# A decoder layer on one core: row scores of the attention by head groups, beside the attention and the output projection

## The edit

Row scores are formed in units within a group of four heads, two PSUM banks in turn (6 and 7), as many heads to a bank as fit. 20 of 48 pieces of work of a batch come beside the output projection of the batch before, 28 beside `attend`. The negated maxima are split before the transpose, and go to the query stack group by group. The normalisation is divided: ACT copies the output and makes the high part, POOL multiplies and makes the low part, DVE inverts the sums. In the rotation ACT makes the high part and POOL the low one. ACT divides the rows of x and forms h3. The tanh and the norms after the attention of a batch go to other places in the next; the Newton steps of two norms are done in one. The clearing of `disp` is issued by ACT.

```diff
+UNITS = [(0, 0, 4), (1, 0, 2), (1, 2, 2)] + [(t, h, 1) for t in (2, 3) for h in range(REP)]
+NU = len(UNITS)
+def row_work():
+    order = []
+    for g in range(KVH):
+        for k in range(NU):
+            order.append((g, k))
+            if g and k == 1:
+                order.append((g - 1, NU))
+    return order + [(KVH - 1, NU)]
+ROWS = row_work()
+LEAD = 20
+BESIDE_OUT = [range(0, 5), range(5, 11), range(11, 14), range(14, LEAD)]
...
+assert LEAD + 28 == len(ROWS) == KVH * (NU + 1)
...
         @block.sync
-            sp.wait_ge(zero_ok, 1)
-            with sp.Fori(0, RT) as i:
-                sp.dma_start(disp[bass.ds(i * P, P), :], zero).then_inc(zeroed, 16)
...
         @block.gpsimd
+            def scale_values(b, c):
+                pool.wait_ge(oc_ok, KVH * b + (c + 1))
+                pool.wait_ge(ri_ok, KVH * b + (c + 1))
+                pool.tensor_tensor(osb, osb, rinv, ALU.mult).then_inc(om_ok, 1)
+            def low_values(b, c):
+                pool.wait_ge(ohi_ok, KVH * b + (c + 1))
+                pool.tensor_tensor(oT_lo[:, c, :], osb, oT_hi[:, c, :], ALU.subtract).then_inc(oTp_ok, 1)
...
         @block.scalar
+            for t in range(NT):
+                divide_x(0, t)
+            for t in range(NT):
+                high_rows(0, t)
+            a.wait_ge(zero_ok, 1)
+            with a.Fori(0, RT) as i:
+                a.dma_start(disp[bass.ds(i * P, P), :], zero).then_inc(zeroed, 16)
+            rope(0)
...
         @block.vector
+            def row_maxima(b, i):
+                g, k = ROWS[i]
+                if k == NU:
+                    return
+                t, h, n = UNITS[k]
+                w = P * (t + 1)
+                v.wait_ge(row_ok, KVH * NU * b + (NU * g + k + 1))
+                v.tensor_reduce(m[:, g, t, h:h + n],
+                                ps[:, 7 - i % 2, 0:n * w].rearrange("p (h w) -> p h w", h=n),
+                                AX.X, ALU.max).then_inc(m_ok, 1)
...
             def batch(b):
-                maxima(b)
+                for i in range(LEAD, LEAD + 12):
+                    row_maxima(b, i)
+                    if has(b, 1) and 6 <= i - LEAD < 10:
+                        ins = x_stat(b + 1, i - LEAD - 6)
...
                 context(b)
+                if has(b, -1):
+                    x3_post(b - 1)
+                for t in range(NT):
+                    add_output(b, t)
+                    if has(b, 1):
+                        for i in BESIDE_OUT[t]:
+                            row_maxima(b + 1, i)
...
         @block.tensor
+            def row_scores(b, i):
+                g, k = ROWS[i]
+                bank = 7 - i % 2
+                if i < 2:
+                    pe.wait_ge(v_ok, 2 * b + (i + 1))
+                elif ROWS[i - 2][1] == NU:
+                    pe.wait_ge(nm_ok, KVH * b + (ROWS[i - 2][0] + 1))
+                else:
+                    pe.wait_ge(m_ok, KVH * NU * b + (NU * ROWS[i - 2][0] + ROWS[i - 2][1] + 1))
...
+                for q in range(QUADS):
+                    c, j = q // NT, q % NT
+                    transposed_scores(2 * q)
+                    transposed_scores(2 * q + 1)
+                    for i in BESIDE[(c, j, 0)]:
+                        row_scores(b, i)
                     if q >= 1:
                         products(q - 1)
+                    for i in BESIDE[(c, j, 1)]:
+                        row_scores(b, i)
...
             def batch(b):
-                row_scores(b)
+                attend(b)
                 if has(b, 1):
                     project(b + 1)
-                attend(b)
+                transpose_context(b)
+                if has(b, 1):
+                    project_values(b + 1)
                 context(b)
-                output(b)
+                for t in range(NT):
+                    output(b, t)
+                    if has(b, 1):
+                        for i in BESIDE_OUT[t]:
+                            row_scores(b + 1, i)
```

More of the change, by code:

```diff
@@ L140, in decoder_kernel @@
         lnB = take("w", 4)
+        nmx = take("w", 4)
+        nm3 = take("w", 4)
         bx_sb = take("w", 2)
@@ L176, in decoder_kernel @@
         sh = take("a", T)
[L177 to L183, removed]
+        sumT = take("a", T)
+        rinv = take("a", T)
+        osb = take("a", T)
+        r16 = take("a", 16)
+        zero = x3s[:, 0, :]
+        nmS = take16("a", T)
         ps = stack.enter_context(nc.psum_tensor("ps", [P, 8, 512], F32))
@@ L568, in add_bias, with select @@
                     pool.tensor_tensor(xr[:, t, :], xr[:, t, :], bo_sb, ALU.add).then_inc(xrb_ok, 1)
-            def select(b):
-                for u in range(PAIRS):
+            def select(b, c, first, last):
+                for u in range(8 * c + first, 8 * c + last):
                     wait_apart(pool, p_ok, PAIRS * b + u + 1, pool_waits)
@@ L601, in batch @@
             def batch(b):
+                select(b, 0, 0, 8)
+                for c in range(1, KVH):
+                    select(b, c, 0, 4)
+                    scale_values(b, c - 1)
+                    select(b, c, 4, 8)
+                    low_values(b, c - 1)
+                scale_values(b, KVH - 1)
+                low_values(b, KVH - 1)
                 if has(b, 1):
-                    rope_cos(b + 1)
-                select(b)
+                    rope(b + 1)
                 add_bias(b)
@@ L650, in _, with divide_x @@
         def _(a):
[L651 to L656, removed]
+            def divide_x(b, t):
+                a.wait_ge(xln_ok, b + 1)
+                a.activation(xb[:, t, :], xb[:, t, :], ACT.Identity, bias=nmx[:, t:t + 1], scale=nw[:, 3, t:t + 1])\
+                    .then_inc(xn_ok, 1)
@@ L657, in project, with high_rows, rope @@
+            def high_rows(b, t):
+                if t == 0:
+                    a.wait_ge(proj_ok, 7 * b)
+                a.wait_ge(xt_ok, NT * b + t + 1)
+                a.activation(xhi[:, :, t * P:(t + 1) * P], ps[:, XT_BANK[t], :].rearrange("p (k t) -> p k t", k=KC),
+                             ACT.Copy).then_inc(xhi_ok, 1)
+            def rope(b):
                 if static(b) and b == 0:
                     a.wait_ge(par_in, 16 * NPAR)
[L659 to L664, removed]
@@ L666, in context @@
-            def context(b):
+                a.wait_ge(kst_in, 16 * 3 * KVH * b)
+                for part in range(2):
+                    a.wait_ge(qst_in[part], 16 * 3 * REP * b)
+                for k in range(6):
+                    if k < 5:
+                        a.wait_ge(proj_ok, 7 * b + k + 1)
+                        a.wait_ge(rot_ok, 5 * b + max(0, k - 1))
+                        a.activation(qb[:, k % 2, :], ps[:, PROJ_BANK[k], :], ACT.Identity,
+                                     bias=bqk_sb[:, CHUNK[k]:CHUNK[k] + 1], scale=1.0 / WSCALE).then_inc(qb_ok, 1)
+                    if k >= 1:
+                        a.wait_ge(rot_ok, 5 * b + k)
+                        a.activation(qk_hi[:, CHUNK[k - 1], :], t1[:, (k - 1) % 2, :], ACT.Copy).then_inc(rhi_ok, 1)
@@ L673, in context @@
                 if static(b) and b == 0:
-                    a.wait_ge(wo_ok, 1)
+                    a.wait_ge(zeroed, 16 * RT)
                 for t in range(NT):
[L676 to L681, removed]
@@ L683, in exps @@
-            def exps(b):
-                for u in range(PAIRS):
-                    n = T - P * (u // 2 % NT)
[L686 to L693, removed]
+                    a.activation(x3s[:, t, :], ctxT, ACT.Tanh, bias=sib[:, t:t + 1], scale=0.5).then_inc(th_ok, 1)
@@ L694, in exps @@
+            def exps(b, c, first, last):
+                for u in range(8 * c + first, 8 * c + last):
+                    n = T - P * (u // 2 % NT)
+                    a.wait_ge(pair_ok, PAIRS * b + u + 1)
+                    if static(b) and b == 0 and u < 4:
+                        a.wait_ge(wo_ok, 1)
+                    elif u >= 4:
+                        a.wait_ge(pv_ok, QUADS * b + (u - 2) // 2)
+                    else:
+                        a.wait_ge(pv_ok, QUADS * b)
                     a.activation(pT[:, u % 4, :, 0:n], ps[:, 2 * (u % 2):2 * (u % 2) + 2, 0:n], ACT.Exp, scale=SC)\
@@ L756, in batch @@
+                exps(b, 3, 6, 8)
+                high_values(b, 2)
+                copy_values(b, 3)
+                if has(b, 1):
+                    high_rows(b + 1, 2)
+                    high_rows(b + 1, 3)
+                high_values(b, 3)
+                if has(b, 1):
+                    rope(b + 1)
+                copy_context(b)
+                copy_sj(b)
+                if has(b, 1):
                     for half in range(2):
@@ L944, in context @@
+                v.wait_ge(rc_ok, KVH * b + (c + 1))
+                v.transpose(rinv, r16.unsqueeze(2).to_broadcast([P, T // DK, DK])).then_inc(ri_ok, 1)
             def context(b):
@@ new lines, in x2_aggr, with x2_post @@
+            def x2_aggr(b, last):
```

(120 more changed lines are left out.)

498 lines of the change are left out of this document (254 added, 244 removed).

## The program it belongs to

```python
x = x + attn(layernorm(x))                    # x: (4, 512, 512) float32
x = x + xattn(ctx, layernorm(x))              # 0.6 * sigmoid(si + sj + b) + 0.4 * adj
x = x + ffn(layernorm(x))                     # 8 experts, top 2, and a shared expert

def attn(x):                                  # 16 heads of 32, 4 key/value heads, causal
    Q, K, V = x @ wq + bq, x @ wk + bk, x @ wv + bv
    Q, K = rope(Q, K)                         # K, V: each used by a group of 4 heads
    s = where(causal, -inf, einsum('bhtd,bhTd->bhtT', Q, K))
    return einsum('bhtT,bhTd->bhtd', softmax(s / sqrt(32)), V) @ o_w + o_b
```

## The kernel as it stood

| | before |
|---|---|
| three runs, median | 913.5 us |
| the profiled execution | 917.29 us, span 915.6 us |
| busy: PE, DVE, ACT, POOL | 724.2, 559.8, 290.2, 210.7 us |
| mean granted TensorE clock | 0.908 of full speed |
| first row scores, end of the last output projection | about 53 us, 456 us |

### Its profile

How to read it: one execution, slowest core, us unless ns; L and a number is a source line. 1 busy time by engine, 2 the same in 40 slices (tenths; PEclk the granted TensorE clock), 3 DMA queues, 4 the chain that set the end, 5 groups by cost and what they waited for, 6 DMA issues and landing times.

```text
span 915.6 us, 15064 instructions
## 1 busy us (share of the span) xinstructions
PE 724.2 (79%) x5010; PEld 398.0 (43%) x5011; DVE 559.8 (61%) x1100; ACT 290.2 (32%) x450; POOL 210.7 (23%) x259
## 2 busy tenths in 40 slices
PE   3567895788866888869843756589999999999895
PEld 2344332443333523413342433356666666665562
DVE  6997747979989797758476855622222222222386
ACT  3202454025530265126222534413333233232220
POOL 0201454014540244414200385000000000000364
PEclk9879998889979998979975897789999999999997
DMA  7199005010370013502514399612222212222598
GB/s 258 41 322 357 6 10 165 23 47 13 99 223 1 2 53 100 182 1 94 179 52 137 123 390 371 233 42 78 92 74 86 91 69 92 82 78 93 185 339 292
DMA packets 64193, 118.54 MB, mean 129 GB/s; under 512 B 7824, under 2 KB 18960, under 8 KB 64144
## 3 DMA queue, kind: packets, MB, share of 16 engines
q1 hardware_dynamic: 51520, 79.47, 26.1%
q0 software_dynamic: 7040, 25.69, 7.9%
q10 hardware_dynamic: 5584, 12.72, 4.1%
HBM read 66.34 MB, written 43.52 MB: 120 GB/s over the span
## 4 chain that ended last, share of the span: by engine, by line
PE 54%; DVE 28%; DMA 7%; ACT 5%; issue 4%; POOL 1%; SPq 1%; ACTq 0%; DVEq 0%; POOLq 0%
PE ps L1440 20%; PE ps L1453 10%; DVE W L922 9%; PE ps L1323 7%; DMA stage<-in_w 4%; PE ps L1358 4%; PE ps L1335 3%; PE ps L1422 2%; ACT W L694 2%; PE ps L1468 2%; DVE W L901 1%; DVE arena L890 1%; PE ps L1231 1%; DVE W L849 1%; PE ps L1249 1%
## 5 line engine op out<-in xcount | busy, mean ns | idle before, releaser
L1440 PE MATMUL ps<-W,arena 128*128 (+1 forms) x1320 | 214.5, 321 | 30.7 <-DVE arena L1153 30.7
L1440 PEld LDWEIGHTS ps<-W,arena 128*128 128x128 f16 x1320 | 131.2, 100 | 112.6 <-DVE arena L1153 30.2
L1173 DVE SCALAR_TENSOR_TENSOR arena<-ps,arena 128x352 f32<-128x352 f32 x55 | 28.9, 525 | 205.6 <-ACT arena L798 205.6
L1453 PE MATMUL ps<-W,arena 128*128 (+3 forms) x495 | 118.3, 384 | 7.7 <-DVE arena L1195 6.3
L1293 PE MATMUL ps<-arena,W 96*128 96x128 f16 (+3 forms) x256 | 67.0, 327 | 50.6 <-DVE arena L953 19.1
L694 ACT ACTIVATE W<-ps 128x1024 f32<-128x1024 f32 (+3 forms) x128 | 81.8, 705 | 60.7 <-PE ps L1335 60.6
L922 DVE TENSOR_REDUCE W<-ps 128x2 f32<-128x256 f32 (+3 forms) x128 | 96.2, 817 | 1.7 <-PE ps L1295 1.6
L1323 PE MATMUL ps<-W 128*32 128x128 f32 (+3 forms) x1024 | 83.9, 445 | 2.3 <-POOL W L575 2.2
L640 POOL DMA_INDIRECT W<-yd,arena x16 | 15.3, 955 | 303.9 <-DMA yd<-arena 285.1
L798 ACT ACTIVATE arena<-ps 128x352 f32<-128x352 f32 x55 | 25.5, 464 | 186.5 <-PE ps L1440 175.1
L575 POOL TENSOR_SCALAR_AFFINE_SELECT W<-W 128x256 f32<-128x256 f32 x128 | 59.0, 468 | 102.2 <-ACT W L694 100.5
(11 more groups left out here) (150 smaller groups left out, 993.2 us busy)
## 6 DMA issues: line engine op xcount, KB each, us to landing
disp<-arena SPq DMA_DIRECT2D x39, 256.0 KB, 5.6
arena<-disp SPq DMA_DIRECT2D x39, 256.0 KB, 2.6
yd<-arena SPq DMA_DIRECT2D x39, 256.0 KB, 2.0
stage<-in_w ACTq DMA_DIRECT2D x10, 704.0 KB, 8.1
W<-W SPq DMA_DIRECT2D x48, 128.0 KB, 2.6
stage<-in_w POOLq DMA_DIRECT2D x4, 1408.0 KB, 6.8
W<-in_x SPq DMA_DIRECT2D x4, 1024.0 KB, 5.4
arena<-in_x SPq DMA_DIRECT2D x4, 1024.0 KB, 6.0
```

The lines of the kernel that those rows point to most:

```text
L1440: ins = pe.matmul(ps[:, 1 + 2 * k + g, 0:FF], left[:, k, c, :], w_cols(off, part * W1N + c * 2 * FF + g * FF, FF), start=(n == 0), stop=(n ...
L1453: ins = pe.matmul(ps[:, 6, :], left[0:r, k, c, :], w_cols(off, 2 * W1N + part * W2N + c * D, D, r), start=(n == 0), stop=(n == 8))
```

## A guess before measuring

Phases in sequence, the first paced by DVE's row maxima, were taken to bound the kernel. Terms -66 (three periods), -23, +14, +20 (clearing) and +6 (router) gave about -49: 865 us, 836 to 895.

## Measured

The kernel now needs 3.1% more time.

The change made the kernel slower: 941.48 us (938.39 to 946.34) against 913.5, a ratio of 1.0311 (95% interval 1.0253 to 1.0369). 865 us had been forecast.

A forecast was written before the change was run, and what follows sets the result against it.

The forecast's parts named there:

- The issues on ACT: Clearing the dispatch buffer, 39 DMA issues, from ACT's queue ahead of the first rotation: 27 us charged, 7 given back.
- The length of a period: One batch of the attention stage: 83 to 85 us for 106.1, 22 less, three times over, 66.
- Projection and rotation: This phase of each batch, less of which is left on DVE, was put at about 18 us.
- The attention: Each head group, 8.27 us before, takes 11 with its share of 28 pieces beside it; 44 for the four.
- The output: Output projection with the other 20 pieces beside it and x3's small steps: 21 us, bounded by DVE.
- What interleaving is worth: Row maxima, 20.94, 20.86 and 23.53 us in the chain of waits, go beside PE's attention and output projection work.
- The last batch and the first pieces: The last batch loses its own maxima, 23 us less; the first batch's 20 leading pieces in the open give 14 back.
- The sentence on the slower side: PE waits at two banks, 0.5 us over 192 pieces, full issues, POOL stretching DVE: near 930 us; slower 0.05.

## Afterwards

### Why the prediction was wrong

The kernel became slower for two reasons that the runs show. First, 39 DMA issues that clear the dispatch buffer moved into ACT's queue ahead of its first eviction, where they take 29.6 us; given back to SP in three parts, the kernel takes 919.9 us instead of 941.5. Second, the gain that should have paid for it didn't come: a period of the attention stage (one batch) takes 105.4 us, and took 106.1 before. The forecast was 83 to 85.

- **The issues on ACT: right.** The prediction charged 27 us for them and gave 7 back; the first row scores came 21.7 us later, and 21.6 us came back with the issues on SP.
- **The length of a period: the step that failed.** It was put at 44 us for the attention, 18 for projection and rotation, and 21 for the output. These measured 49.3, 30.1 and 26.0. Over three periods that is 64 of the 76 us between forecast and measurement; the last batch and the first pieces, below, make up the rest.
- **Projection and rotation, 30.1 for 18: the largest miss.** The prediction took 18 us because less is left on DVE when work moves to ACT and POOL; that would fit the old stage of 24 us without its five casts of 1.20, and the rest at its old durations, though the prediction doesn't show its working. But DVE's step of the rotation takes 3.90 us in the mean, as it did before (3.89 to 4.07), with less in it. POOL now has two products in a step where it had one. The one that it had fell beside DVE's cast, which it stretched to 1.20 us; the two fall beside the sine product and the addition. DVE's sine product takes 1.03 to 1.38 us and most of its additions 1.47, where both take 0.69 without POOL. With POOL's part of the rotation left out the step takes 2.82 us, the stage 26.0 and the kernel 925.3. Of the other 8 us, two pieces of work that the prediction doesn't name at this place are seen: the context's sums, 3.8 us at a granted clock of 0.50 when the rotation is over, and x3's statistics (for the norm ahead of the router) between DVE's steps, 0.69 us each. What they cost the kernel isn't shown: with the sums put ahead of the values, and POOL's long runs held off DVE's small steps, it took 939.8 us.
- **The attention, 49.3 for 44.** 4.4 us of the excess of 5.3 went with one wait, which stands in two of the four head groups at 1.41 us: ACT's copy of the negated maxima stood behind exponentials whose scores PE had yet to form, while PE stood still for the bank that this copy frees. With the copy two exponentials earlier the attention takes 44.9 us and the kernel 919.7. The prediction goes by the busy time of the engines, and the order of ACT's queue in the attention has no place in it. Cutting DVE's maxima to 8 columns, in contrast, took only 1.4 us from the attention.
- **The output, 26.0 for 21.** It had been put at 21 as bounded by DVE, but DVE is busy for only 17.1 of the 26.0. PE and DVE take turns: 12 products, then pieces of which PE can form two ahead. With four banks for the pieces and a granted clock of 0.98 instead of 0.86 it takes 21.4. At equal clock the banks are worth 1.9 us (21.4 for 23.3, at 0.98) to 3.2 (22.8 for 26.0, at 0.86), the clock 1.4 to 2.7. Why the clock stood at 0.86 in some kernels and at 0.98 in others, with the same products in this stage, stays open: the copy alone and the banks alone had 0.98, both together 0.86.
- **What interleaving is worth.** The pieces in their new form take 35.2 us a batch when they stand alone, and cost 22.9 beside attention and output. So at most 12 us are hidden (the pieces alone ran at a granted clock of 0.57); but the maxima's phase that they replace was only 24 us. As far as it can be worked out, the prediction set the 24 us against an extra cost of 11 and 9 (44 less 33 for the attention, and 21 less 12 for the output). That cost measured 9.1 and 13.8, against an attention that was itself slower: 40.2 us without any piece, at a granted clock of 0.92, where the old one took about 34 at 1.00.
- **The last batch and the first pieces.** Less 23 had been forecast for the last batch and plus 14 for the 20 leading pieces in the open. The last batch fell from 82.6 to 68.4 us, 14 less, and its attention still carries 28 pieces (48.1 us); the leading pieces took 17.3, at a granted clock of 0.50 behind a wait of PE of 9.8 us.

The sentence on the slower side named waits at two banks, the 33 us of issues in full and POOL's stretch of DVE, with 930 us. The waits and the stretch did occur; the issues cost 21.7 us net, not 33. But 930 doesn't follow from its own figures: 192 waits of 0.5 us are 96, which on the forecast of 865 makes 961 before anything else is added. With the maxima cut to 8 columns the kernel took 28 us less, so the waits for them cost about that, not 96. That 930 lies near the measured time is therefore partly luck. The chance of this side, 0.05, was far too low.

A part of the change's idea holds: with the issues on SP, the earlier copy and four banks the kernel takes 889.7 us, a ratio of 0.973 (0.9701 to 0.9759) to the kernel before. A period then takes 98.2 us, still 14 above the forecast.

### What to carry to other kernels

Before work is moved to an engine that is said to have time, read what its queue holds in front of the next thing that others wait for: 39 issues in ACT's queue cost 21.6 us, and one copy two exponentials too late cost 21.8, a part of it through the clock of a later stage. A duration that a DVE operation had while no POOL operation ran beside it can't be used for a place where POOL will work beside it. And when row work is spread beside other products, price its new form by itself first: here it cost 35 us, at a low granted clock, where the old form took 24, and the 12 us that interleaving hid at most only made up for that.

### What the runs showed of the hardware

- Products and additions of two SBUF tensors (128x512) on DVE take 0.69 us alone and took 1.03 to 1.47 beside POOL's operations. Some operations with one SBUF input are stretched too: the cast of the kernel before took 1.20 instead of 0.43. A step of 128x4 elements that takes 0.16 took 5.44 beside a POOL operation of 5.51. The kernel before has such steps as well: beside POOL's low parts of 5.54 and 3.10 us, two steps of a norm took 4.09 and 3.80 where others take 0.17. With POOL made to wait, the kernel with the context's sums moved fell from 957.8 to 939.8 us. Shuffles (0.72), statistics (0.69) and maxima read from PSUM (0.54 to 0.69) were not stretched. The Trainium skill, page "SBUF — State Buffer", section "SBUF: two separate sides", describes an exclusive lock on a pair of SBUF ports which DVE and GpSimd (POOL) share, held for a whole instruction. The trace agrees: the step of 5.44 us ends within 0.02 us of POOL's operation.
- The granted clock of TensorE fell where PE had little to do, and stayed down into the next stage. The leading pieces ran at 0.50, the lower level of 1.2 GHz, behind a wait of PE of 9.83 us for a DMA. With the issues back on SP, and so without PE's pause of 22.2 us ahead of the first eviction, they ran at 0.50 as well, behind a wait of 10.71. The output's stage without its products had 0.61, and the attention that followed took 54.6 us at 0.88 instead of 49.3 at 1.00. So taking PE work out of a stage that waits for DVE gave nothing here: 939.9 us for 941.5.
